# First keys of a cross-attention block split whole and spread by three engines, with the start of its programs reordered

## The chip, the cores and the metric

The kernel runs on all eight cores of one Trainium2 chip, each core on its own 1024 rows of x. The metric is the device time of the slowest core, in microseconds (us). The engines have these names: PE is TensorE, which multiplies matrices (PEld is its weight load), DVE is VectorE, ACT is ScalarE, POOL is GpSimd, and SP is SyncE, which here only issues transfers (DMA).

## The reference

For each of 4 batches of 2048 rows of width 512 (ctx has 154 keys, 16 heads of width 32):

```
n   = layernorm(x)
q, k, v = n Wq, ctx Wk, ctx Wv                    # per head
p   = softmax(where(mask == 0, -inf, q k^T / sqrt(32)))
x   = x + (p v) Wo^T
x   = x + mole(relu(mole(layernorm(x), W1)), W2)   # each mole: base product + gated low-rank experts
```

Everything is float32.

## The kernel before

A float32 operand of a large product is held as two parts, a rounded one (HI, made by ACT) and what is left of it (LO, made by DVE or POOL by a subtraction). Each product then takes three passes, HI·HI, HI·LO and LO·HI. So nearly every tile is first copied by ACT and then subtracted by another engine. `prepare(("xT", 0, c))` does this for quarter c of the transposed x, `prepare(("wk", g))` for the key weights of head group g, and `take(("K", g))` and `take(("Q", t, g, WHOLE))` for the key and query products of group g (4 heads each) and row half t.

The layernorm ahead of the queries is folded in: product M(g) gives the column means of Wq, `prepare(("centre", g))` subtracts them, and the row factor rstd is applied when scores are read. rstd comes from `prepare(("stats", t, s))` (three small DVE instructions) and `power` on POOL.

Attention is cut into 32 units u: unit u is row half u // 16, head group u % 16 // 4 and 128-row tile u % 4. For each unit, `score(u)` on PE makes the scores of four heads, `read_scores(u)` on DVE reads them (four instructions at L1147), `exps(u)` on ACT takes the exponentials, `normalise(u)` on POOL divides, and `transpose_probs` follows three units later. After unit u, each engine does the stages that the table PLAN lists at u. Every engine runs its own program strictly in its written order, with waits on semaphores. The table BEFORE lists the stages ahead of unit 0. So the order around the change is written by hand and nothing schedules it.

The first head group's keys are handled in their own way. `key_blocks(0)` names eight 32-row blocks of the tile `keys`, two for each head. ACT copies each block from PSUM (eight instructions) and DVE subtracts each (eight instructions). For groups 1 to 3 the whole product is split into `k_parts` (one ACT and one DVE instruction, 128x154 each), and SP moves the parts into the eight blocks by eight DMAs, for which `score` waits on `keys_placed[g]`.

`warm(n)` issues n small matmuls whose result nobody reads. SP issues the loads in one order at the start: Wq and Wk of group 0, ctx, four quarters of xT, the mask, row tile 0 of x, Wq and Wk of groups 1 to 3, the other row tiles, and then later weights (Wv, AR12, Bb).

ACT's program ahead of unit 0 is, in the code's words:

```
prepare(("ctx",)); prepare(("wk", 0)); prepare(("wq", 0))
for c in range(C): prepare(("xT", 0, c))
take(("K", 0)); take(("Q", 0, 0, WHOLE))
prepare(("wk", 1)); prepare(("wk", 2))
```

Of the kernel before, what the change touches and what calls it, by code (L numbers as in the profile page):

```python
# [44 lines left out]
Q = 32  # L45
# [12 lines left out]
def raw(ap):  # L58

    return ap.bitcast(F32)  # L60
# [5 lines left out]

BEFORE = [("M", 0), ("K", 0), ("Q", 0, 0, WHOLE), ("M", 1)]
PLAN = {
    0: [("K", 1)],
    1: [("K", 2)],  # L70
# [145 lines left out]
def build(nc, xT, x, ctx, mask, Wq, Wk, Wv, Wo, Wf, AR12, Bb, out):  # L216
    with ExitStack() as stack:
# [134 lines left out]
        keys_zeroed = sem("keys_zeroed")  # L352
        keys_placed = [sem(f"keys_placed{g}") for g in range(G)]
        zeros = sem("zeros")
        ident_step = sem("ident_step")
# [40 lines left out]
        PLACED = 2 * HG * 16  # L396

        def blocks(t, j):
            return t * FC + j + 1
# [20 lines left out]
        with nc.Block() as block:  # L420

            @block.sync
            def _(sp):
# [3 lines left out]
                for c in range(C):  # L427
                    sp.dma_start(xT_raw[:, LO, c, :], xT[0, :, c, :]).then_inc(xT0_loaded[c], 16)  # L428
                sp.dma_start(mask_in[:, 0, :, :], mask_rows[0]).then_inc(loaded["mask0"], 16)
                sp.dma_start(xrow0[:, 0, :], x_rows[0, :, 0, :]).then_inc(x0_loaded[0], 16)  # L430
                sp.dma_start(wq_raw[:, 1:G, LO, :, :], Wq[:, 1:G, :, :]).then_inc(loaded["wq123"], 16)
# [40 lines left out]
            def _(pe):  # L472
                def score(u):

                    t, g, s = u // UNITS, u % UNITS // SUB, u % SUB
                    if s == 0 and t == 0:
                        if g == 0:
                            pe.wait_ge(lo["K"], 1)
                        else:
                            pe.wait_ge(keys_placed[g], PLACED)  # L480
# [210 lines left out]
                stage(BEFORE[0])  # L691
                warm(11)
                pe.wait_ge(constants, 2)
                for a in BEFORE[1:]:
                    stage(a)
                for u in range(ALL_UNITS):
                    score(u)
                    if u >= LAG:
                        transpose_probs(u - LAG)
                    for a in stages(u):  # L700
                        stage(a)
# [81 lines left out]
            def _(act):  # L783
# [40 lines left out]
                def take(a):  # L824
# [26 lines left out]
                    if a[0] == "K":  # L851
                        g = a[1]
                        if g == 0:
                            act.wait_ge(keys_zeroed, 1)
                            for place, rows in key_blocks(0):
                                last = copy(place[:, HI, :], psum[rows, 0:KEYS])
                        else:

                            if g >= 3:
                                act.wait_ge(keys_placed[g - 2], PLACED)  # L860
                            last = copy(k_parts[:, g % 2, HI, :], psum[:, 0:KEYS])
                    elif a[0] == "Q":
# [13 lines left out]
                    elif a[0] == "X":  # L876
                        last = copy(xnT[:, HI, :, a[2] * P:(a[2] + 1) * P],
                                    psum[:, :].rearrange("p (c k) -> p c k", c=C))
                    last.then_inc(hi[a[0]], 1)

                def exps(u):
# [51 lines left out]
                prepare(("wk", 0))  # L933
                prepare(("wq", 0))
                for c in range(C):
                    prepare(("xT", 0, c))
                take(("K", 0))
                take(("Q", 0, 0, WHOLE))
# [53 lines left out]
            def _(dve):  # L992
# [90 lines left out]
                def take(a):  # L1083

                    if a[0] == "Z" or a[:2] == ("Y", 0) or (a[0] in ("Q", "PV", "Y") and a[3] == 0):
                        return
# [17 lines left out]
                    if a[0] == "K":  # L1104
                        if a[1] == 0:
                            for place, rows in key_blocks(0):
                                last = less(place[:, LO, :], psum[rows, 0:KEYS], place[:, HI, :])
                        else:
                            own = k_parts[:, a[1] % 2, :, :]
                            last = less(own[:, LO, :], psum[:, 0:KEYS], own[:, HI, :])  # L1110
                    elif a[0] == "Q":
# [12 lines left out]
                    elif a[0] == "X":  # L1124
                        cols = slice(a[2] * P, (a[2] + 1) * P)
                        last = less(xnT[:, LO, :, cols], psum[:, :].rearrange("p (c k) -> p c k", c=C),
                                    xnT[:, HI, :, cols])
                    last.then_inc(lo[a[0]], 1)

                def read_scores(u):  # L1130
# [100 lines left out]
                prepare(("wk", 0))  # L1231
                prepare(("wq", 0))
                for c in range(C):
                    prepare(("xT", 0, c))
                prepare(("mask", 0))
                take(("K", 0))
                prepare(("stats", 0, 0))
                take(("Q", 0, 0, WHOLE))
                for u in range(ALL_UNITS):
                    read_scores(u)  # L1240
                    if u > 0:
                        invert(u - 1)
                    for a in stages(u - 1):
                        take(a)
                    if u >= LAG:
                        probs_lo(u - LAG)
                    for a in PREPARE_LO.get(u, ()):
                        prepare(a)
# [40 lines left out]
            def _(pool):  # L1289
# [76 lines left out]
                nc.gpsimd.memset(raw(vals[:, :, :, :, :]), 0.0).then_inc(zeros, 1)  # L1366
                nc.gpsimd.memset(raw(ar[:, :, :]), 0.0).then_inc(zeros, 1)
                power(0, 0, 1)
                prepare(("wk", 1))
# [79 lines left out]
```

## Time and profile before

| what | value |
|---|---|
| median of 3 timed runs | 380.74 us (380.2 to 381.15) |
| profiled execution: span of the slowest core (core 4) | 377.8 us |
| profiled execution: spans of the eight cores | 372.2 to 377.8 us |
| PE busy | 358.2 us, 95% of the span |
| DVE, ACT, POOL busy | 186.3, 158.8, 98.3 us |
| DMA | 23.61 MB |

The profiled execution's own time is known as its span, from the first to the last instruction; what lies around the span isn't in the trace. The difference between the median of the timed runs and this span is 2.9 us. The busy share is a mean over stages: PE is nearly full over most of the span, but in the first 50 us it waits often.

### The profile page before, as it was taken

The page shows a single profiled execution, that of the slowest core. Times are in us where ns is not written, and L with a number is a line of the kernel's source. Part 1 is how long each engine was busy: PE and PEld are TensorE (multiplying, and loading weights), DVE is VectorE, ACT ScalarE, POOL GpSimd, SP SyncE. Part 2 cuts the span into 40 slices and gives each one's busy share as a digit, 9 for nine tenths or more (in the row PEclk, how much of TensorE's full clock was granted, in tenths as well). Part 3 has the DMA queues.
Part 4 walks back from the last instruction along what each step waited for, and adds up shares of the span by engine and source line. Part 5 has one row for each costly group of instructions (what it writes and reads, how often), then busy time and mean ns, then how long its engine had stood idle before and what let it go on. Part 6 is the DMA issues. An engine that isn't in the chain of part 4 may idle for free.

```text
span 377.8 us, 4918 instructions; the slowest of 8 cores (372.2 to 377.8 us)
## 1 busy us (share of the span) xinstructions
PE 358.2 (95%) x1690; PEld 288.5 (76%) x1690; DVE 186.3 (49%) x563; ACT 158.8 (42%) x457; POOL 98.3 (26%) x122
## 2 busy tenths in 40 slices
PE   7688898889999999999999999999999999999995
PEld 7566677667888877887878777877788778777774
DVE  4579998799887994424352523223431010101023
ACT  3647987989887797302232222222211010101010
POOL 9245767649657466000000000000000000000000
PEclk9988999899999999999999999999999999999998
DMA  7996205400003013007940000000030000000002
GB/s 127 287 304 136 54 10 180 155 0 2 1 3 105 8 23 147 0 0 212 333 180 0 0 3 0 0 2 0 0 113 0 0 2 0 0 2 0 0 2 111
DMA packets 12472, 23.61 MB, mean 62 GB/s; under 512 B 960, under 2 KB 3520, under 8 KB 11968
## 3 DMA queue, kind: packets, MB, share of 16 engines
q1 hardware_dynamic: 12448, 23.30, 20.6%
q8 instruction: 14, 0.23, 0.2%
q14 instruction: 10, 0.08, 0.1%
HBM read 20.25 MB, written 2.10 MB: 59 GB/s over the span
## 4 chain that ended last, share of the span: by engine, by line
PE 78%; DVE 11%; DMA 5%; SPq 2%; issue 2%; POOL 2%; DVEq 0%; ACT 0%; ACTq 0%
PE bank L636 24%; PE bank L673 23%; PE bank L573 16%; DVE probs L1147 4%; PE bank L655 4%; DMA wq_raw<-Wq 3%; PE bank L487 2%; PE bank L644 2%; PE bank L497 2%; DMA xT_raw<-xT 2%; DVE pT L995 1%; PE bank L551 1%; SPq L428 1%; DVE wq L995 1%; PE bank L611 1%
## 5 line engine op out<-in xcount | busy, mean ns | idle before, releaser
L1177 DVE SCALAR_TENSOR_TENSOR hid_pair<-bank,hid_pair 128x512 fp32r<-128x512 f32 x30 | 20.7, 691 | 123.8 <-ACT hid_pair L929 123.8
L929 ACT ACTIVATE hid_pair<-bank 128x512 fp32r<-128x512 f32 x30 | 17.8, 598 | 146.1 <-PE bank L644 146.1
L636 PE MATMUL bank<-xnT,wf_late 128*128 128x512 f32 x312 | 76.9, 394 | 0.0
L673 PE MATMUL bank<-wf_late,hid_pair 128*128 128x512 f32 x288 | 70.7, 392 | 0.0
L636 PEld LDWEIGHTS bank<-xnT,wf_late 128*128 128x128 f32 x312 | 58.5, 187 | 15.3
L673 PEld LDWEIGHTS bank<-wf_late,hid_pair 128*128 128x128 f32 x288 | 53.9, 188 | 12.1
L888 ACT ACTIVATE probs<-probs,neg_top 128x154 f32<-128x154 f32 x128 | 52.5, 415 | 7.5 <-DVE neg_top L1147 7.2
L1147 DVE CUSTOM_DVE_ANT_0 probs<-bank,bias,rstd 128x154 f32<-128x154 f32 x128 | 40.7, 374 | 9.9 <-PE bank L487 8.1
L1343 POOL TENSOR_TENSOR normed<-probs,inv_total 128x512 f32<-128x512 f32 x32 | 33.4, 1043 | 36.0 <-DVE inv_total L1156 34.0
L487 PE MATMUL bank<-keys,qT 128*128 128x308 f32 x128 | 27.5, 326 | 3.7 <-DVE neg_top L1147 1.9
L1293 POOL TENSOR_TENSOR rstd<-var_eps,minus_half 128x1 f32<-128x1 f32 x16 | 10.3, 645 | 79.3 <-DVE var_eps L1066 64.6
L487 PEld LDWEIGHTS bank<-keys,qT 128*128 128x128 f32 x128 | 20.7, 191 | 11.0 <-DVE neg_top L1147 6.7
L573 PE MATMUL bank<-xnT,wq 128*128 128x512 f32 x96 | 26.1, 421 | 2.6 <-DVE wq L995 1.5
L573 PE MATMUL bank<-pT,vals 128*128 128x512 f32 x96 | 26.5, 420 | 0.8 <-DVE pT L995 0.8
L888 ACT ACTIVATION_READ_ACCUMULATOR probs<-probs,neg_top 128x1 f32 x128 | 24.5, 191 | 0.0
L573 PEld LDWEIGHTS bank<-xnT,wq 128*128 128x128 f32 x96 | 18.5, 200 | 7.2 <-issue 3.2
L995 DVE TENSOR_TENSOR pT<-bank,pT 128x512 fp32r<-128x512 f32 x32 | 21.9, 683 | 2.7 <-ACT pT L785 2.5
L573 PE MATMUL bank<-wo,oT 128*128 128x512 f32 x96 | 23.0, 394 | 0.0
L573 PEld LDWEIGHTS bank<-pT,vals 128*128 128x128 f32 x96 | 18.1, 198 | 4.9 <-DVE pT L995 1.4
L573 PEld LDWEIGHTS bank<-wo,oT 128*128 128x128 f32 x96 | 17.7, 188 | 3.6
L785 ACT ACTIVATE pT<-bank 128x512 fp32r<-128x512 f32 x32 | 19.0, 594 | 2.9 <-PE bank L500 2.7
L497 PE MATMUL bank<-ident,normed 128*128 128x128 f32 x128 | 19.2, 272 | 0.0
(125 smaller groups left out, 498.5 us busy)
## 6 DMA issues: line engine op xcount, KB each, us to landing
wf_late_raw<-Wf SPq DMA_DIRECT2D x2, 2048.0 KB, 20.4
out<-xrow SPq DMA_DIRECT2D x8, 256.0 KB, 2.2
wf_late_raw<-Wf SPq DMA_DIRECT2D x1, 1536.0 KB, 12.3
xT_raw<-xT SPq DMA_DIRECT2D x4, 256.0 KB, 10.6
xrow<-x SPq DMA_DIRECT2D x4, 256.0 KB, 13.1
wv_raw<-Wv SPq DMA_DIRECT2D x1, 1024.0 KB, 18.0
xT_raw<-xT SPq DMA_DIRECT2D x1, 1024.0 KB, 6.9
wo_raw<-Wo SPq DMA_DIRECT2D x1, 1024.0 KB, 9.9
```

The source lines that it names most:

```text
L487: last = pe.matmul(score_bank[p][:, 0:PAIR], qT[:, g % 2, p, s * P:(s + 1) * P], keys[:, g, p, j, :], start=(j == HI), stop=(j == LO))
L497: pe.transpose(p_bank[u % 2][:, h * P:(h + 1) * P], normed[:, u % RING, h * P:(h + 1) * P], ident[:, :])
L573: last = pe.matmul(place[:, 0:cols], *pairs[n], start=(n == 0), stop=(n == len(pairs) - 1))
L636: pe.matmul(f1_bank[j % 2][:, :], wf(j, 0, i)[:, c * P:(c + 1) * P], xnT[:, k, c, :], start=(n == 0), stop=False)
L673: pe.matmul(y_bank[s][:, :], hid(j, i)[:, s * P:(s + 1) * P], wf(j, 1, k), start=(j == 0 and (i, k) == PARTS[0]), stop=False)
L785: return nc.scalar.activation(place, source, ACT.Copy)
L888: last = nc.scalar.activation(own, own, ACT.Exp, bias=neg_top[:, u % DEPTH, h:h + 1], scale=-1.0, accum_out=total[:, u % DEPTH, h:h + 1])
L929: nc.scalar.activation(hid(j, HI), f1_bank[j % 2][:, :], ACT.Relu).then_inc(h_hi, 1)
L995: return nc.vector.tensor_tensor(place, whole, raw(high), ALU.subtract)
L1147: last = nc.vector.tensor_tensor_reduce(out=probs[:, u % DEPTH, h, :], in0=score_bank[h // 2][:, cols], in1=bias[:, t, s, :], scale=rstd[: ...
L1177: nc.vector.scalar_tensor_tensor(out=hid(j, LO), in0=f1_bank[j % 2][:, :], scalar=0.0, in1=raw(hid(j, HI)), op0=ALU.max, op1=ALU.subtract) ...
L1343: nc.gpsimd.tensor_tensor(own[:, 0:HG * P].rearrange("p (h k) -> p h k", h=HG), probs[:, u % DEPTH, :, 0:P], inv.to_broadcast([P, HG, P]), ...
```

## The change

It has five parts, all at the start of the program.

1. The keys of group 0 are split whole: ACT writes the HI part and DVE the LO part of the 128x154 product into `k_parts`, as the other groups already do. Then three engines copy both parts at once into the eight blocks: ACT two blocks, DVE three, POOL three (each 32x2x154). `score(0)` waits for `key0_placed` (ACT, DVE) and `key0_pool`.
2. On ACT and DVE this stands ahead of the four quarters of xT, where the key work stood behind them.
3. M(1), which needs Wq of groups 1 to 3, goes behind `score(0)` on PE.
4. On DVE the mask's bias goes behind the first query split. The row statistics of tile 0 keep their place behind xT, but the eight key blocks that stood ahead of them are gone; and SP issues row tile 0 of x ahead of the mask.
5. The warming matmuls between M(0) and K(0) are 7 instead of 11, and 6 are added behind the first query product.

```diff
-BEFORE = [("M", 0), ("K", 0), ("Q", 0, 0, WHOLE), ("M", 1)]
+BEFORE = [("M", 0), ("K", 0), ("Q", 0, 0, WHOLE)]
 PLAN = {
-    0: [("K", 1)],
+    0: [("M", 1), ("K", 1)],
...
+        KEY0_ACT, KEY0_DVE, KEY0_POOL = (0, 4), (1, 3, 6), (2, 5, 7)
...
+                sp.dma_start(xrow0[:, 0, :], x_rows[0, :, 0, :]).then_inc(x0_loaded[0], 16)
                 sp.dma_start(mask_in[:, 0, :, :], mask_rows[0]).then_inc(loaded["mask0"], 16)
-                sp.dma_start(xrow0[:, 0, :], x_rows[0, :, 0, :]).then_inc(x0_loaded[0], 16)
...
                         if g == 0:
-                            pe.wait_ge(lo["K"], 1)
+                            pe.wait_ge(key0_placed, 2)
+                            pe.wait_ge(key0_pool, 3)
...
                 stage(BEFORE[0])
-                warm(11)
+                warm(7)
                 pe.wait_ge(constants, 2)
                 for a in BEFORE[1:]:
                     stage(a)
+                warm(6)
...
+                def place_keys0():
+                    act.wait_ge(keys_zeroed, 1)
+                    act.wait_ge(hi["K"], 1)
+                    act.wait_ge(lo["K"], 1)
+                    for n, (place, rows) in enumerate(key_blocks(0)):
+                        if n in KEY0_ACT:
+                            last = copy(place, raw(k_parts[rows, 0, :, :]))
+                    last.then_inc(key0_placed, 1)
...
                 prepare(("wq", 0))
+                take(("K", 0))
+                place_keys0()
                 for c in range(C):
                     prepare(("xT", 0, c))
-                take(("K", 0))
                 take(("Q", 0, 0, WHOLE))
...
+                pool.wait_ge(lo["K"], 1)
+                pool.wait_ge(constants, 3)
+                pool.wait_ge(zeros, 3)
+                for n, (place, rows) in enumerate(key_blocks(0)):
+                    if n in KEY0_POOL:
+                        nc.gpsimd.tensor_copy(place, raw(k_parts[rows, 0, :, :])).then_inc(key0_pool, 1)
+                        pool.wait_ge(key0_pool, KEY0_POOL.index(n) + 1)
                 power(0, 0, 1)
```

PE's program from the first warming matmuls to the score of unit 1, before (`mean_of` marks warming and M, `ctxT,wk` is K, `xnT,wq` is Q, `keys,qT` a score):

```order
L687 MATMUL bank<-mean_of 128x128 x6
L551 MATMUL bank<-wq_raw,mean_of 128x128 x4
L687 MATMUL bank<-mean_of 128x128 x11
L573 MATMUL bank<-ctxT,wk 128x256 x12
L573 MATMUL bank<-xnT,wq 128x512 x12
L551 MATMUL bank<-wq_raw,mean_of 128x384 x4
L487 MATMUL bank<-keys,qT 128x308 x4
L573 MATMUL bank<-ctxT,wk 128x256 x12
L487 MATMUL bank<-keys,qT 128x308 x4
```

The same place on PE in the changed program:

```order
L692 MATMUL bank<-mean_of 128x128 x6
L556 MATMUL bank<-wq_raw,mean_of 128x128 x4
L692 MATMUL bank<-mean_of 128x128 x7
L578 MATMUL bank<-ctxT,wk 128x256 x12
L578 MATMUL bank<-xnT,wq 128x512 x12
L692 MATMUL bank<-mean_of 128x128 x6
L492 MATMUL bank<-keys,qT 128x308 x4
L556 MATMUL bank<-wq_raw,mean_of 128x384 x4
L578 MATMUL bank<-ctxT,wk 128x256 x12
L492 MATMUL bank<-keys,qT 128x308 x4
```

The 128x384 rows (M(1)) moved from ahead of the first score to between it and K(1), and six warming matmuls took their place.

ACT's program from the weights of group 0 to the exponentials of unit 0, before:

```order
L785 ACTIVATE wq<-wq_raw 128x512
L785 ACTIVATE xnT<-xT_raw 128x512 x4
L785 ACTIVATE keys<-bank 32x154 x8
L785 ACTIVATE qT<-bank 64x512 x2
L785 ACTIVATE wk<-wk_raw 128x512 x2
```

The same place on ACT in the changed program:

```order
L791 ACTIVATE wq<-wq_raw 128x512
L791 ACTIVATE k_parts<-bank 128x154
L791 ACTIVATE keys<-k_parts 32x2x154 x2
L791 ACTIVATE xnT<-xT_raw 128x512 x4
L791 ACTIVATE qT<-bank 64x512 x2
L791 ACTIVATE wk<-wk_raw 128x512 x2
```

The key work moved ahead of xT and shrank from eight instructions to three; the weights of groups 1 and 2 still stand ahead of the first exponentials.

DVE's program from the weights of group 0 to the first score that it reads, in the changed program:

```order
L1008 TENSOR_TENSOR wq<-wq_raw,wq 128x512
L1008 TENSOR_TENSOR k_parts<-bank,k_parts 128x154
L1144 CAST keys<-k_parts 32x2x154 x3
L1008 TENSOR_TENSOR xnT<-xT_raw,xnT 128x512 x4
L1070 BN_STATS stats<-xrow_68 128x6
L1072 BN_AGGR moments<-stats 128x2
L1049 TENSOR_SCALAR var_eps<-moments 128x1
L1008 TENSOR_TENSOR qT<-bank,qT 64x512 x2
L1093 TENSOR_SCALAR bias<-mask_in 128x616
```

Before, the mask's bias and eight 32x154 subtractions into `keys` stood between the rows of xnT and the statistics.

## Rows read from the trace of the kernel before

**Rows 1.** Spans of the cores and their mean granted clock.

```profile
core 0: 377.4 us, clock 0.982
core 4: 377.8 us, clock 0.984
core 7: 372.2 us, clock 0.995
```

**Rows 2.** Chain that ended last, core 4: start us, us, what.

```profile
9.10 10.75 DMA wq_raw<-Wq
...
19.98 4.51 PE bank L551 x8
...
27.34 0.56 POOL rstd L1293
```

**Rows 3.** Timeline of DVE, core 4: start us, us, what [idle before <-releaser].

```profile
9.36 0.69 DVE L995 TENSOR_TENSOR wk<-wk_raw,wk 128x512 fp32r<-128x512 f32 x1
...
21.32 1.41 DVE L995 TENSOR_TENSOR qT<-bank,qT 64x512 fp32r<-64x512 f32 x2
...
27.93 0.38 DVE L1147 CUSTOM_DVE_ANT_0 probs<-bank,bias,rstd 128x154 f32<-128x154 f32 x1
...
29.22 0.29 DVE L995 TENSOR_TENSOR k_parts<-bank,k_parts 128x154 fp32r<-128x154 f32 x1
29.42 1.55 DVE L995 TENSOR_TENSOR wq<-wq_raw,wq 128x512 fp32r<-128x512 f32 x1
```

**Rows 4.** Timeline of DVE, core 0: the read of unit 1's scores.

```profile
26.45 0.38 DVE L1147 CUSTOM_DVE_ANT_0 probs<-bank,bias,rstd 128x154 f32<-128x154 f32 x1 [2.41 <-PE bank L487]
```

**Rows 5.** Timeline of core 7: q's first product; unit 1's score and its read.

```profile
11.53 4.23 PE L573 MATMUL bank<-xnT,wq 128*128 128x512 f32 x12
...
23.50 0.72 PE L487 MATMUL bank<-keys,qT 128*128 128x308 f32 x4
...
24.10 0.38 DVE L1147 CUSTOM_DVE_ANT_0 probs<-bank,bias,rstd 128x154 f32<-128x154 f32 x1 [0.91 <-PE bank L487]
```

**Rows 6.** Timeline of PE, core 4.

```profile
7.25 4.20 PE L687 MATMUL bank<-mean_of 128*128 128x128 f32 x22
...
14.01 3.02 PE L573 MATMUL bank<-xnT,wq 128*128 128x512 f32 x12 [1.14 <-DVE xnT L995]
...
24.91 1.59 PE L573 MATMUL bank<-ctxT,wk 128*128 128x256 f32 x12
...
31.12 4.55 PE L573 MATMUL bank<-xnT,wq 128*128 128x512 f32 x12 [1.30 <-DVE wq L995]
...
39.38 0.84 PE L487 MATMUL bank<-keys,qT 128*128 128x308 f32 x4 [1.17 <-DMA keys<-k_parts]
```

**Rows 7.** Timeline of PE, core 0: the same stretch.

```profile
11.30 1.66 PE L573 MATMUL bank<-ctxT,wk 128*128 128x256 f32 x12 [0.17 <-DVE wk L995]
...
17.79 2.82 PE L551 MATMUL bank<-wq_raw,mean_of 128*128 128x384 f32 x8 [2.03 <-DMA wq_raw<-Wq]
...
23.15 2.64 PE L573 MATMUL bank<-ctxT,wk 128*128 128x256 f32 x12 [1.54 <-POOL wk L1301]
...
38.08 1.39 PE L487 MATMUL bank<-keys,qT 128*128 128x308 f32 x4 [2.85 <-DMA keys<-k_parts]
```

**Rows 8.** Timeline of ACT, core 4.

```profile
12.52 2.70 ACT L785 ACTIVATE xnT<-xT_raw 128x512 fp32r<-128x512 f32 x4 [2.67 <-DMA xT_raw<-xT]
...
17.54 1.21 ACT L785 ACTIVATE qT<-bank 64x512 fp32r<-64x512 f32 x2
...
28.55 0.30 ACT L785 ACTIVATE k_parts<-bank 128x154 fp32r<-128x154 f32 x1
```

**Rows 9.** Timeline of POOL, core 4.

```profile
23.40 2.52 POOL L1301 TENSOR_TENSOR wk<-wk_raw,wk 128x512 fp32r<-128x512 f32 x2 [1.47 <-ACT wk L785]
```

**Rows 10.** Stretches of 2 us, core 4, then core 0: engines, PEclk, DMA share, GB/s.

```profile
22.00:24.00 2.00, 2.00 (x6) 1.09 (x4) 0.69 (x1) 1.15 (x2) 0.60 (x1) 0.50 0.95 328
...
40.00:42.00 2.00, 2.00 (x7) 1.65 (x6) 1.59 (x8) 1.43 (x6) 1.33 (x3) 0.50 0.00 0
```

More of the change, by code:

```diff
@@ L353, in build @@
         keys_placed = [sem(f"keys_placed{g}") for g in range(G)]
+        key0_placed, key0_pool = sem("key0_placed"), sem("key0_pool")
         zeros = sem("zeros")
@@ L852, in take @@
                         g = a[1]
[L853 to L861, printed above, removed]
+                        if g == 2:
+                            act.wait_ge(key0_placed, 2)
+                            act.wait_ge(key0_pool, 3)
+                        if g >= 3:
+                            act.wait_ge(keys_placed[g - 2], PLACED)
+                        last = copy(k_parts[:, g % 2, HI, :], psum[:, 0:KEYS])
                     elif a[0] == "Q":
@@ L1083, in take @@
                 def take(a):
-                    if a[0] == "Z" or a[:2] == ("Y", 0) or (a[0] in ("Q", "PV", "Y") and a[3] == 0):
+                    if a[0] in ("Z", "M") or a[:2] == ("Y", 0) or (a[0] in ("Q", "PV", "Y") and a[3] == 0):
                         return
@@ L1104, in take @@
                     if a[0] == "K":
[L1105 to L1110, printed above, removed]
+                        own = k_parts[:, a[1] % 2, :, :]
+                        last = less(own[:, LO, :], psum[:, 0:KEYS], own[:, HI, :])
                     elif a[0] == "Q":
@@ L1128, in take, with place_keys0 @@
                     last.then_inc(lo[a[0]], 1)
+                def place_keys0():
+                    dve.wait_ge(keys_zeroed, 1)
+                    dve.wait_ge(lo["K"], 1)
+                    for n, (place, rows) in enumerate(key_blocks(0)):
+                        if n in KEY0_DVE:
+                            last = nc.vector.tensor_copy(place, raw(k_parts[rows, 0, :, :]))
+                    last.then_inc(key0_placed, 1)
                 def read_scores(u):
@@ L1232, in _ @@
                 prepare(("wq", 0))
+                take(("K", 0))
+                place_keys0()
                 for c in range(C):
                     prepare(("xT", 0, c))
-                prepare(("mask", 0))
-                take(("K", 0))
                 prepare(("stats", 0, 0))
                 take(("Q", 0, 0, WHOLE))
+                prepare(("mask", 0))
                 for u in range(ALL_UNITS):
@@ L1367, in _ @@
                 nc.gpsimd.memset(raw(ar[:, :, :]), 0.0).then_inc(zeros, 1)
+                pool.wait_ge(keys_zeroed, 1)
+                pool.wait_ge(hi["K"], 1)
+                pool.wait_ge(lo["K"], 1)
+                pool.wait_ge(constants, 3)
+                pool.wait_ge(zeros, 3)
+                for n, (place, rows) in enumerate(key_blocks(0)):
+                    if n in KEY0_POOL:
+                        nc.gpsimd.tensor_copy(place, raw(k_parts[rows, 0, :, :])).then_inc(key0_pool, 1)
+                        pool.wait_ge(key0_pool, KEY0_POOL.index(n) + 1)
                 power(0, 0, 1)
```

## The prediction

> **What bounds the kernel now.** I read the spans of the cores first: the slowest is core 4 with 377.8 us, core 0 follows with 377.4, and core 7 needs 372.2 [rows 1]. The metric is the slowest core, so a gain on core 4 alone counts only until core 0 is the slowest. The sum below is made against these spans; the timed runs have a median of 380.74, and I add the difference of 2.9 us back at the end.
>
> Then I read the chain that ended last, over the first 30 us. On core 4 it waits for the load of Wq of groups 1 to 3, which lands at 19.85 (9.10 + 10.75), then for M(1), which takes 4.51 us, then for the scores of unit 0, the row statistics of tile 1 and their rstd on POOL [rows 2]. That leads to the first read of unit 1's scores at 27.93 [rows 3]. I take this read as the marker of the start phase. Span less marker is 349.9 us on core 4, 377.4 − 26.45 = 350.9 on core 0 and 372.2 − 24.10 = 348.1 on core 7 [rows 1, 3, 4, 5]. So what follows the marker is nearly one length on every core, and the 2.8 us between these cores come later, from other causes; one of them is priced below. The change acts ahead of the marker. The question is how far the marker moves, on core 4 and on core 0.
>
> **The score of unit 0.** Today it stands behind M(1), which ends at 24.5 [rows 2]. In the changed order it needs only q and the keys. On core 4:
>
> - Seven warming matmuls take 7/11 of 4.20, so they end at 9.9 [rows 6]; K(0) needs Wk's LO part, which ends at 9.36 + 0.69 = 10.05 [rows 3]. K(0) runs from 10.1 and takes 1.66, as on core 0 [rows 7]: 11.8.
> - The split takes 0.30 on ACT [rows 8] and 0.29 on DVE [rows 3], with a little handover: 12.5. Then ACT copies two blocks of 308 elements a partition. No row shows this copy. It lies between the 0.30 of 154 elements and the 0.67 of 512 (2.70/4) [rows 8]; between these points a line gives 0.46, so I take 0.45 each, 0.9 in all (bounds 0.6 to 1.35). xT begins at 13.4 instead of 12.52.
> - xT takes 2.70, the last LO part 0.69, and q's last quarter 3.02/4: q ends at about 17.6 [rows 3, 6, 8]. It ended at 17.0 before, so q gets later by 0.6. That is the price of putting keys ahead of x.
> - q's split costs 0.6 on ACT (1.21/2) and 1.41 on DVE [rows 3, 8]: 19.6. In that time PE does the six warming matmuls. The statistics lie ahead of DVE's split, while ACT is still at q; the mask's bias behind it lies beside the score.
>
> So unit 0's scores are complete at about 20.3 and M(1) follows. If it runs as on core 0, where it takes 2.82 [rows 7], it ends at 23.1. Removed are four warming matmuls, eight ACT copies and eight DVE subtractions; added are six warming matmuls and three small copies on POOL, which has nothing to do there until rstd.
>
> **Where the gain ends.** The next thing on PE is K(1), and it needs the LO part of wk of group 1. POOL makes that from 23.40 to 24.66 (2.52/2), because ACT must wait for the load of Wk of groups 1 to 3 [rows 9]. The change doesn't touch this load. K(1) starts at 24.91 today [rows 6], and can start at 24.8 at best. So some 4 us on unit 0's scores buy 0.1 us on K(1). K(1) takes 1.59 [rows 6], and from the start of the score to the first read there are 0.6 us [rows 5]: the marker can stand at 27.0 on core 4. POOL's rstd of tile 1 must be there by then. It follows the two wk subtractions, which end at 25.92 [rows 9], and takes 0.56 [rows 2]: 26.5, if the statistics, no longer behind the first read, are early. If the row tile came no earlier than it is used now, there would be no gain; I take the early end. The gain at the marker is 0.9 us on core 4 (bounds 0 and 0.9).
>
> On core 0 the same steps run later. K(0) starts at 11.30 already with eleven warming matmuls, since it waits for wk [rows 7], so fewer of them bring nothing and PE idles instead. K(0) ends at 12.96; 1.6 us for split and spread, 2.70 for xT, 0.7 and 0.75 as above put q's end at 18.8, its split at 20.8, the scores at 21.4, and M(1)'s end at 24.2. K(1) started at 23.15 there [rows 7]; now it would wait for M(1) until 24.15. But it took 2.64 against 1.59 on core 4, at half clock after an idle time of 1.54. At full clock the marker is 24.15 + 1.59 + 0.6 = 26.3, against 26.45 [rows 4]. So core 0 gains 0.1 us, or nothing.
>
> **A shared port.** DVE's subtraction of wq takes 1.55 us at 29.42, when POOL is at work too, where the same shape took 0.69 at 9.36 [rows 3]. If POOL's three copies get into xT's LO parts in this way, they cost up to 0.86 there. By the Trainium skill's "SBUF — State Buffer", section "SBUF: two separate sides", DVE and GpSimd share a pair of ports as an exclusive lock, and a DVE instruction with two SBUF inputs blocks fully. By that rule the three engines' spread is partly one after the other, and the sum on core 0 would be later by up to that 0.86. The trace agrees with a slower DVE, and doesn't say which port. Core 4 has 1.6 us to spare there (M(1)'s end at 23.1 against 24.66), core 0 none; I take no loss in the sum and keep the 0.86 for the range.
>
> **Given back later.** M(1) ran at a granted clock of 0.50, that is 1.2 of 2.4 GHz [rows 10], after an idle time, and q of group 1 took 4.55 after 1.30 us of idle time [rows 6]. If PE runs at full clock there, it comes earlier to unit 4's score, which waits for the DMA of group 1's keys: 1.17 us on core 4, but 2.85 on core 0 [rows 6, 7]. After that longer wait, core 0 ran at 0.50 [rows 10], and it is the core with the longest remainder, 350.9. If core 4 now waits as core 0 does, it takes over that remainder: 27.0 + 350.9 = 377.9, and the gain at its marker is gone. If it keeps its own, it ends at 27.0 + 349.9 = 376.9.
>
> **The sum.** Core 4: 376.9 to 377.9. Core 0: 26.3 + 350.9 = 377.2 without a loss, and up to 1.2 more if q's product runs at half clock, as on core 7 (4.23 against 3.02) [rows 5, 6]. I take 377.8 for the slowest of them, the middle of core 0's bounds and the upper part of core 4's. That is no change: 377.8 + 2.9 = 380.7 us.
>
> **The rivals.**
>
> 1. *Forecast: no change (chance 0.50).* The load of wk and then M(1) hold K(1), and the slowest core ends within 0.3% (1.1 us, about what a measurement of this kernel can tell from no change).
> 2. *Faster (0.24).* Both cores gain at the marker, and PE's fuller start spares the later half-clock stretches too. With core 7's remainder, core 4 would end at 27.0 + 348.1 = 375.1; with half of the way there 376.5, or 379.4 us timed. For it speaks that PE has less idle time from 17 to 24; against it, that core 0's loss comes from a wait for a DMA that the change leaves alone.
> 3. *Slower: M(1) becomes what K(1) waits for (0.26).* Between K(0) and q, PE now idles from 12.96 to about 15.2 on core 0, where q used to follow K(0) at once. If the clock falls there, q ends later by 1.2 (core 7's case); if M(1) too runs at half clock it adds 4.51 − 2.82 = 1.7 [rows 2, 7]. Then the marker on core 0 is at 27.5 to 29.2, and the slowest core ends at 378.4 to 380.1: 381.3 to 383.0 timed. It decides from where q ends on core 0 later than 20 or so, which puts the marker 1.1 us later than today. For it speaks the idle time that the new order makes; against it, the six warming matmuls just ahead of the score. The Trainium skill's "TensorE: Matmul & The Clock Gate", part "The HAM clock gate", says that the throttled clock is the default and only activity releases it. By that rule four warming matmuls fewer and a longer idle time ahead of q speak for this case; M(1)'s 4.51 after an idle time agrees with it.
>
> **Range and chances.** The low end takes half of the second case, 379.2; the high end the third up to 382.5, which leaves out M(1) and q both at half clock with POOL's 0.86 on top. Faster by over 0.3%: 0.24; within: 0.50; slower: 0.26.
>
> **What would show it.** Right: unit 0's scores read at about 20.4 on core 4; K(1) within 0.3 us of where POOL's first wk subtraction ends, or of M(1)'s end on cores whose wk lands early; the marker near 27 on the slow cores and later than before on the fast ones, whose spans come closer to the slowest. Wrong: if K(1) waits for neither; if q's end gets later by over 2 us; or if the marker moves on every core by the same amount and the remainder doesn't stay as it is.

## The result: slower by 0.64%

The changed kernel takes 383.7 us (median of 20 runs) against 380.85 for the kernel before (20 runs beside it). The ratio is 1.0064 [1.0046, 1.0082]. The forecast was no change at 380.7, with a range up to 382.5, so the prediction was wrong. The same kernel measured once more (experiment 5) gave 381.16 against 379.18, a ratio of 1.004 [1.0017, 1.0062]. The sign is the same in both. Every ratio and mean span here leaves out runs in which the cores of one die ran at a lower clock and the time was some per cent longer, such as one of these 20 (411.57).

The spans of three cores in the profile after, which answer to [rows 1]:

```profile
core 1: 378.2 us, clock 0.986
...
core 3: 378.8 us, clock 0.979
core 4: 381.5 us, clock 0.969
```

Two things are mixed here. Cores 0 to 3 are one die, and their slowest is 378.8, 1.4 above core 0's 377.4, the slowest of that die before [rows 1]. Cores 4 to 7 lose more, and part of it for a reason of their own, which two stretches of core 4's trace show (engines' busy time, then PEclk, DMA share, GB/s):

```profile
160.00:164.00 4.00, 4.00 (x20) 3.29 (x19) 2.44 (x4) 2.12 (x4) 0.00 (x0) 1.00 0.00 0
...
182.00:186.00 4.00, 4.00 (x17) 3.35 (x16) 1.67 (x6) 0.72 (x2) 0.93 (x1) 0.81 1.02 331
```

A granted clock of 0.81 in the middle of the kernel stands in this profile alone, on cores 4 to 7 at the same time, and in none of the other eleven profiles of this study. It makes longer what follows the marker (the first read of unit 1's scores): span less marker is 350.0, 348.6, 348.1 and 350.2 on cores 0 to 3, and 354.2, 352.3, 351.5 and 354.7 on cores 4 to 7. Experiment 5 shows that the change is slower without it. So I look for the cause ahead of the marker, where the change acts.

The chain that ended last on core 4, at the start (start us, us, what), answers to [rows 2]:

```profile
10.62 1.69 PE bank L578 x12
12.33 0.31 ACT k_parts L791
12.66 0.33 DVE k_parts L1008
...
13.10 0.46 ACT keys L791
13.57 0.46 ACT keys L791
...
14.05 0.64 ACT xnT L791
...
14.72 0.70 DVE xnT L1008
...
15.56 4.59 PE bank L578 x12
```

Before, the chain began with the load of Wq and with M(1) [rows 2]. Now it is one line from Wk's load through K(0), the split on ACT, the split on DVE, ACT's two copies, and the first HI and LO parts of xT, to q. From the end of K(0) to the first product of q nothing is left for PE. PE's timeline on core 4 (start us, us, what [idle before <-releaser]) answers to [rows 6]:

```profile
15.56 4.58 PE L578 MATMUL bank<-xnT,wq 128*128 128x512 f32 x12 [3.26 <-DVE xnT L1008]
19.97 1.50 PE L692 MATMUL bank<-mean_of 128*128 128x128 f32 x12
...
22.65 2.74 PE L556 MATMUL bank<-wq_raw,mean_of 128*128 128x384 f32 x8
24.93 1.88 PE L578 MATMUL bank<-ctxT,wk 128*128 128x256 f32 x12
```

The idle time ahead of q was 1.14 before [rows 6] and is 3.26 now, and q takes 4.58 where it took 3.02. So q ends at 20.14 against 17.03 (14.01 + 3.02): 3.1 us later. M(1) ends at 25.39 by its row, and K(1) stands directly behind it, without an idle time (neighbouring products overlap in these rows by some tenths, here from 24.93 to 25.39; the six warming matmuls stand there as x12 and M(1)'s four as x8). On core 1, which lost most of cores 0 to 3, the same happens later and worse:

```profile
11.85 1.95 PE L578 MATMUL bank<-ctxT,wk 128*128 128x256 f32 x12
17.06 5.46 PE L578 MATMUL bank<-xnT,wq 128*128 128x512 f32 x12 [3.26 <-DVE xnT L1008]
...
25.04 2.74 PE L556 MATMUL bank<-wq_raw,mean_of 128*128 128x384 f32 x8
27.32 1.88 PE L578 MATMUL bank<-ctxT,wk 128*128 128x256 f32 x12
```

Stretches of 2 us on core 1 show the clock. PE is idle in the first, and q begins in the second:

```profile
14.00:16.00 2.00, 0.00 (x0) 0.00 (x0) 1.57 (x4) 1.49 (x4) 1.18 (x3) 0.97 1.08 362
16.00:18.00 2.00, 0.94 (x2) 0.84 (x3) 1.78 (x3) 1.75 (x4) 0.21 (x1) 0.50 0.94 257
```

After 3.26 us without a matmul q runs on this core at a granted clock of 0.50, that is 1.2 of 2.4 GHz. On core 0, after the same idle time, the clock stays at 1.00 from 14 to 18. The idle time is 3.26 on every core in this profile and 3.26 or 3.27 in that of experiment 5. q took 3.04 on four of these 16 cores and 4.39 to 5.46 on twelve.

DVE on core 4 answers to [rows 3]:

```profile
13.09 1.28 DVE L1144 CAST keys<-k_parts 32x308 fp32r<-32x308 f32 x3
14.72 2.50 DVE L1008 TENSOR_TENSOR xnT<-xT_raw,xnT 128x512 fp32r<-128x512 f32 x4 [0.34 <-ACT xnT L791]
...
22.23 1.49 DVE L1093 TENSOR_SCALAR bias<-mask_in 128x616 bf16<-128x616 int32 x1
23.76 0.38 DVE L1164 CUSTOM_DVE_ANT_0 probs<-bank,bias,rstd 128x154 f32<-128x154 f32 x1
...
27.25 0.38 DVE L1164 CUSTOM_DVE_ANT_0 probs<-bank,bias,rstd 128x154 f32<-128x154 f32 x1 [0.60 <-PE bank L492]
```

ACT on the same core, to [rows 8]:

```profile
13.10 0.93 ACT L791 ACTIVATE keys<-k_parts 32x308 fp32r<-32x308 f32 x2 [0.47 <-DVE k_parts L1008]
14.05 2.19 ACT L791 ACTIVATE xnT<-xT_raw 128x512 fp32r<-128x512 f32 x4
20.17 1.21 ACT L791 ACTIVATE qT<-bank 64x512 fp32r<-64x512 f32 x2 [3.92 <-PE bank L578]
21.40 1.15 ACT L791 ACTIVATE wk<-wk_raw 128x512 fp32r<-128x512 f32 x2
```

And POOL, to [rows 9]:

```profile
13.20 1.51 POOL L1393 CAST keys<-k_parts 32x308 fp32r<-32x308 f32 x3 [1.78 <-ACT k_parts L791]
...
22.11 2.73 POOL L1319 TENSOR_TENSOR wk<-wk_raw,wk 128x512 fp32r<-128x512 f32 x2 [3.17 <-ACT wk L791]
```

POOL's wk waits for ACT, and on this core ACT isn't waiting for the load: it goes from q's split (20.17 + 1.21) straight on to wk at 21.40. On core 4 the marker is at 27.25 (27.93 before). On the eight cores it moved from 26.45, 25.22, 25.60, 27.51, 27.93, 24.38, 23.89 and 24.10 to 24.28, 29.64, 27.75, 28.58, 27.25, 24.93, 26.37 and 26.36. The mean goes from 25.6 to 26.9.

### The profile page after: what moved, and what is told of

Its sections match the earlier page's. It is cut to its first block, busy times and chain, and to the rows that moved or that the text cites. A ratio compares the mean times of both kernels' runs of the same rounds, so it can differ in the third digit from the quotient of the medians.

```text
span 381.5 us, 4925 instructions; the slowest of 8 cores (374.3 to 381.5 us)
## 1 busy us (share of the span) xinstructions
PE 361.6 (95%) x1694; PEld 293.6 (77%) x1694; DVE 185.0 (48%) x559; ACT 157.6 (41%) x452; POOL 100.0 (26%) x125
## 4 chain that ended last, share of the span: by engine, by line
PE 82%; DVE 9%; DMA 4%; issue 2%; POOL 1%; ACT 1%; DVEq 0%; SPq 0%; ACTq 0%; POOLq 0%
PE bank L641 24%; PE bank L678 23%; PE bank L578 20%; PE bank L660 4%; DVE probs L1164 3%; PE bank L492 3%; PE bank L502 2%; PE bank L649 2%; DMA wk_raw<-Wk 2%; DMA xT_raw<-xT 2%; DVE pT L1008 1%; PE bank L616 1%; PE bank L608 1%; DVE wq L1008 1%; DVE qT L1008 1%
## 5 line engine op out<-in xcount | busy, mean ns | idle before, releaser
L641 PEld LDWEIGHTS bank<-xnT,wf_late 128*128 128x128 f32 x312 | 59.2, 190 | 15.2
L578 PE MATMUL bank<-xnT,wq 128*128 128x512 f32 x96 | 27.7, 441 | 5.1 <-DVE xnT L1008 3.3
L578 PE MATMUL bank<-pT,vals 128*128 128x512 f32 x96 | 28.0, 439 | 0.7 <-DVE pT L1008 0.5
L578 PEld LDWEIGHTS bank<-xnT,wq 128*128 128x128 f32 x96 | 19.7, 213 | 9.9 <-issue 5.7
L578 PEld LDWEIGHTS bank<-pT,vals 128*128 128x128 f32 x96 | 19.2, 211 | 5.0 <-DVE pT L1008 1.3
```

Of the source, the lines that this page charges most:

```text
L578: last = pe.matmul(place[:, 0:cols], *pairs[n], start=(n == 0), stop=(n == len(pairs) - 1))
L641: pe.matmul(f1_bank[j % 2][:, :], wf(j, 0, i)[:, c * P:(c + 1) * P], xnT[:, k, c, :], start=(n == 0), stop=False)
```

## The experiments

They were timed in three groups, each on a chip of its own and beside the kernel before, whose median was 379.65 (experiments 1 to 4), 379.18 (5 to 7) and 379.45 (8 to 10). Beside the ratio, which goes by the slowest core, I give the mean span of all eight cores over the runs that the ratio compares. It is 374.8 for the kernel before in all three groups, so I compare it between groups too; its standard error is 0.1 to 0.2.

**1. Keys behind x again.** The changed kernel, with part 2 of the change undone on ACT and DVE:

```diff
-                take(("K", 0))
-                place_keys0()
                 for c in range(C):
                     prepare(("xT", 0, c))
+                take(("K", 0))
+                place_keys0()
```

> The changed kernel with one part undone: on ACT and DVE the key split and its spread stand behind the four quarters of xT again (still split whole and spread by three engines). Theory START (PE idles 3.3 us between K(0) and q, q's product then runs at half clock, M(1) behind the score comes late and K(1) waits for it): q follows K(0) within 1.5 us and takes 3.0 to 3.4 us on at least six cores, its end moves from 17.2 to 22.5 back to 15 to 17.5 us, K(1) starts where POOL's first wk subtraction ends on most cores, and the first read of unit 1 is at 24 to 27 us on every core; ratio to the kernel before 0.996 to 1.001. Theory LATER (the loss lies behind the start, in the stretch from 167 to 195 us where the four cores of one die ran at a granted clock of 0.81): the start may get better, but the ratio stays at 1.005 or above.

Measured: 379.32, ratio 0.9998 [0.9979, 1.0018]; mean span 374.4, 2.6 below the 377.0 of the whole change (experiment 5). PE on core 0:

```profile
11.75 3.15 PE L578 MATMUL bank<-xnT,wq 128*128 128x512 f32 x12
...
18.46 2.74 PE L556 MATMUL bank<-wq_raw,mean_of 128*128 128x384 f32 x8
22.49 1.67 PE L578 MATMUL bank<-ctxT,wk 128*128 128x256 f32 x12 [1.29 <-POOL wk L1319]
```

q follows K(0) without an idle time here (on three cores with 0.5 to 0.9), M(1) is done at 21.20, and K(1) waits for POOL's wk on six cores; on the other two it stands directly behind M(1). The markers are 23.73 to 26.38. q still took 4.1 to 4.5 on three cores. So the loss comes with the order in which keys stand ahead of x, and the rest of the change together brings nothing that can be measured.

**2. M(1) ahead of the score again.** The changed kernel, with the table as before and without the six warming matmuls behind q:

```diff
-BEFORE = [("M", 0), ("K", 0), ("Q", 0, 0, WHOLE)]
+BEFORE = [("M", 0), ("K", 0), ("Q", 0, 0, WHOLE), ("M", 1)]
...
-    0: [("M", 1), ("K", 1)],
+    0: [("K", 1)],
...
-                warm(6)
```

> The changed kernel with M(1) ahead of the first score again, in the place of the six warming matmuls behind q. Theory START: q's product still runs at half clock on most cores (5.5 or 4.6 us), but M(1) runs while ACT and DVE split q, so K(1) starts 1.5 to 2 us earlier on the cores where it waited for M(1); the first read of unit 1 at 24 to 28 us; ratio 1.000 to 1.004. Theory LATER: ratio 1.005 or above with the start better by the same amount.

Measured: 380.67, ratio 1.0028 [1.0004, 1.0053]; mean span 376.2. PE on core 0:

```profile
16.13 4.59 PE L578 MATMUL bank<-xnT,wq 128*128 128x512 f32 x12 [3.26 <-DVE xnT L1007]
...
24.12 1.66 PE L578 MATMUL bank<-ctxT,wk 128*128 128x256 f32 x12 [0.26 <-POOL wk L1318]
```

ACT on the same core:

```profile
21.98 1.15 ACT L790 ACTIVATE wk<-wk_raw 128x512 fp32r<-128x512 f32 x2
```

q is as slow as in the whole change (4.46 to 5.46 on six cores), but M(1) no longer stands behind q's split, and K(1) waits for POOL again on seven cores. POOL in turn waits for ACT, which on six cores goes from q's split to wk without waiting for the load: so the late q holds K(1) by this way too. Of the 2.2 us of mean span that the change costs, 0.8 go with M(1)'s place (and the six warming matmuls) and 1.4 stay.

**3. Warming matmuls between K(0) and q.** The changed kernel with the idle time filled:

```diff
-                for a in BEFORE[1:]:
-                    stage(a)
+                stage(BEFORE[1])
+                warm(14)
+                stage(BEFORE[2])
```

> The changed kernel with 14 more warming matmuls between K(0) and q, which fill the idle time of 3.3 us. Theory START: q's product takes 3.0 us on nearly every core where it took 4.6 to 5.5 us, q ends 1.5 to 2.4 us earlier there, and K(1) follows by the same amount until it meets POOL's wk subtraction; ratio 0.999 to 1.003. If q's length had another cause than the idle time (its operands, DVE's pace), it would stay at 4.6 to 5.5 us. Theory LATER: ratio 1.005 or above.

Measured: 379.53, ratio 0.9999 [0.9976, 1.0021]; mean span 375.3. PE on core 7:

```profile
14.63 3.29 PE L692 MATMUL bank<-mean_of 128*128 128x128 f32 x28
18.05 3.04 PE L578 MATMUL bank<-xnT,wq 128*128 128x512 f32 x12
...
23.60 2.74 PE L556 MATMUL bank<-wq_raw,mean_of 128*128 128x384 f32 x8
25.89 1.89 PE L578 MATMUL bank<-ctxT,wk 128*128 128x256 f32 x12
```

This is the run that tells the clock from the order: keys still stand ahead of x, and only PE's idle time is filled. q starts 3.26 behind K(0)'s end on five cores, as without the filling, and later on three (3.60 to 4.12), where the warming matmuls themselves were slower (4.05 to 4.57 against 3.29). Its operands are made at the same pace (xT's LO parts in 2.50). Yet q took 3.04 or 3.05 on all eight cores, and the loss in the ratio is gone. K(1) still stands behind M(1) on six cores, and 0.5 us of mean span is left (375.3 against 374.8); by this measure the half clock was worth 1.7 (377.0 against 375.3). In the one profile the mean marker, 26.5, is only 0.3 earlier than in experiment 5, as K(0) happened to begin 0.5 later; the 1.7 rests on the mean spans.

**4. M(1) behind the score alone.** The kernel before with this one part of the change:

```diff
-BEFORE = [("M", 0), ("K", 0), ("Q", 0, 0, WHOLE), ("M", 1)]
+BEFORE = [("M", 0), ("K", 0), ("Q", 0, 0, WHOLE)]
...
-    0: [("K", 1)],
+    0: [("M", 1), ("K", 1)],
...
-                    if a[0] == "Z" or a[:2] == ("Y", 0) or (a[0] in ("Q", "PV", "Y") and a[3] == 0):
+                    if a[0] in ("Z", "M") or a[:2] == ("Y", 0) or (a[0] in ("Q", "PV", "Y") and a[3] == 0):
```

The last pair only lets DVE pass over M(1) in the table.

> The kernel before with one part alone: M(1) behind the first score. Theory START: the first score now waits for the eight key blocks on DVE and q's split (22.7 us on the slowest core, 21.0 on the next) and M(1) follows it, so K(1) starts at 24.5 to 26.5 us on every core instead of 21.8 to 24.9, and the first read of unit 1 is 1 to 2.5 us later on the cores whose weights land early and up to 1 us later on the slowest; ratio 1.001 to 1.005. If M(1)'s place were harmless, K(1) would stay where it was, ratio 1.000 or less.

Measured: 380.85, ratio 1.0038 [1.0016, 1.0059]; mean span 376.9. PE on core 3:

```profile
21.26 1.51 PE L487 MATMUL bank<-keys,qT 128*128 128x308 f32 x4 [5.02 <-DVE qT L995]
22.57 4.84 PE L551 MATMUL bank<-wq_raw,mean_of 128*128 128x384 f32 x8
26.95 1.88 PE L573 MATMUL bank<-ctxT,wk 128*128 128x256 f32 x12
```

The wait for the split keys and queries, which M(1) used to fill, leaves PE idle for 5.02, and now M(1) is the product at half clock: 3.79 to 5.12 on the eight cores. K(1) starts at 26.95, although POOL's first wk subtraction ended at 22.78. The mean marker is 28.4 against 25.6; of these 2.8, an estimate of 1.6 is the clock (M(1) less its 2.82 at full clock [rows 7], on the mean of the cores), and the rest M(1)'s later place. So the mechanism of the change shows here at another product, and this part alone costs as much as the whole (376.9 and 377.0).

**5. The changed kernel once more.** No edit: the kernel of the result again, to see whether the 0.81 of cores 4 to 7 made the difference.

> The changed kernel once more, unchanged, beside the next two on one chip. Theory START: the ratio to the kernel before is 1.003 to 1.008 again, with q's product at 4.5 to 5.5 us on at least five cores and unit 1's first read at 26 to 30 us on those, whether or not any core shows a granted clock of 0.81 later. Theory LATER: where no core shows 0.81 the ratio is 1.000 to 1.002.

Measured: 381.16, ratio 1.004 [1.0017, 1.0062]; mean span 377.0, 2.2 above the kernel before. Here no stretch shows 0.81. PE on core 5:

```profile
16.42 5.46 PE L578 MATMUL bank<-xnT,wq 128*128 128x512 f32 x12 [3.26 <-DVE xnT L1008]
```

The theory that the loss came from the middle of the kernel falls. Span less marker is 349.6 on the mean here and 349.4 in the kernel before, while the mean marker is 26.8 against 25.6: what this profile lost, it lost ahead of the marker. In the first measurement cores 0 to 3 had a mean span of 377.2, as in this one, but cores 4 to 7 had 379.5 against 376.7. So the 1.0064 has a part in it that belongs to that die in that measurement. How large it is in the ratio stays open, as I have no spans core by core of the kernel before from there; its median was 380.85 there and 379.2 to 379.7 beside the experiments.

**6. Keys behind x, eleven warming matmuls.** Experiment 1 and `warm(11)` as in the kernel before:

```diff
-                warm(7)
+                warm(11)
...
-                take(("K", 0))
-                place_keys0()
                 for c in range(C):
                     prepare(("xT", 0, c))
+                take(("K", 0))
+                place_keys0()
```

> The changed kernel with the keys behind xT on ACT and DVE and eleven warming matmuls between M(0) and K(0) as before (six behind q kept). Theory START: without the shorter warming, K(0) takes 1.7 us and q 3.0 to 3.4 us on at least seven cores (with the keys behind xT alone, K(0) took 2.9 on one core and q 4.1 to 4.5 on three); unit 1's first read follows POOL's wk subtraction on every core, at 24 to 26.5 us; ratio 0.995 to 0.999. If the shorter warming was harmless, it is as with the keys behind xT alone, 1.000.

Measured: 378.16, ratio 0.9973 [0.9947, 0.9999]; mean span 374.1. PE on core 3:

```profile
12.98 3.02 PE L578 MATMUL bank<-xnT,wq 128*128 128x512 f32 x12
...
23.34 1.66 PE L578 MATMUL bank<-ctxT,wk 128*128 128x256 f32 x12 [1.06 <-POOL wk L1319]
```

q is at full clock on seven cores, M(1) on all, and K(1) waits for POOL's wk everywhere. The markers are 23.31 to 25.43, on the mean 24.3. Whether the four warming matmuls that experiment 1 lacks were worth anything isn't shown: the mean spans are 374.4 there, 374.1 here and 374.5 in experiment 10, the same kernel again.

**7. Wk of groups 1 to 3 first.** Experiment 6, and in SP's order Wk and row tile 1 ahead of Wq, with M(1) behind K(1) and the preparations moved to match:

```diff
-                sp.dma_start(wq_raw[:, 1:G, LO, :, :], Wq[:, 1:G, :, :]).then_inc(loaded["wq123"], 16)
                 sp.dma_start(wk_raw[:, 1:G, LO, :, :], Wk[:, 1:G, :, :]).then_inc(loaded["wk123"], 16)
                 sp.dma_start(xrow0[:, 1, :], x_rows[0, :, 1, :]).then_inc(x0_loaded[1], 16)
+                sp.dma_start(wq_raw[:, 1:G, LO, :, :], Wq[:, 1:G, :, :]).then_inc(loaded["wq123"], 16)
...
-    0: [("M", 1), ("K", 1)],
-    1: [("K", 2)],
+    0: [("K", 1)],
+    1: [("M", 1), ("K", 2)],
```

> The kernel with the keys behind xT and eleven warming matmuls, and now Wk of groups 1 to 3 and row tile 1 of x loaded ahead of Wq of groups 1 to 3, with M(1) behind the score of unit 1 and the centring of Wq of group 1 behind the reads of unit 1. Theory START, in which the load of Wk holds K(1) once M(1) does not: Wk lands 2.5 to 3 us earlier, K(1) starts 1.5 to 3 us earlier than without the exchange and unit 1's first read is at 22 to 25 us; what follows the read gets longer by 0 to 1 us, since wq of group 1 is ready later; ratio 0.991 to 0.998. If the load does not hold K(1), its start stays within 0.5 us and the ratio at 0.997 to 1.000.

Measured: 379.43, ratio 0.9984 [0.9953, 1.0015]; mean span 374.0. PE on core 4:

```profile
19.42 1.67 PE L578 MATMUL bank<-ctxT,wk 128*128 128x256 f32 x12 [0.64 <-POOL wk L1319]
...
37.39 1.39 PE L492 MATMUL bank<-keys,qT 128*128 128x308 f32 x4 [5.08 <-DMA keys<-k_parts]
39.50 4.48 PE L578 MATMUL bank<-xnT,wq 128*128 128x512 f32 x12
```

A stretch of 4 us on the same core, ahead of that wait, with the DMA share next to last:

```profile
26.00:30.00 4.00, 3.51 (x17) 2.77 (x16) 3.93 (x16) 2.20 (x10) 2.39 (x4) 1.00 1.04 168
```

The load of wk did hold K(1): it now starts at 18.4 to 20.8, 2.8 us earlier on the mean than in experiment 6. The markers are 21.58 to 23.95, 1.8 earlier, as the read now waits for POOL's rstd on six cores. But unit 4's score waits for group 1's keys, 0.58 to 5.08 on the eight cores; they go by DMA while the later weights still fill the DMA engines (share 1.04). After its wait core 4 runs q of group 2 at half clock (4.48); on the eight cores it took 3.0 to 4.7. Unit 4 is read at 34.7 to 38.4 as in experiment 6 (36.1 to 38.4), and little is left of the gain (mean span 374.0 against 374.1).

**8. Keys behind x, M(1) ahead of the score.** Experiment 6 with experiment 2's table and without `warm(6)`:

```diff
-BEFORE = [("M", 0), ("K", 0), ("Q", 0, 0, WHOLE)]
+BEFORE = [("M", 0), ("K", 0), ("Q", 0, 0, WHOLE), ("M", 1)]
...
-    0: [("M", 1), ("K", 1)],
+    0: [("K", 1)],
...
-                warm(7)
+                warm(11)
...
-                warm(6)
```

> The version with the keys behind xT and eleven warming matmuls, now with M(1) ahead of the first score again, in the place of the six warming matmuls behind q. It tells what M(1)'s new place is worth by itself once the keys do not stand ahead of x. If it is worth something: on cores whose Wq of groups 1 to 3 lands late M(1) runs at half clock again (4.5 us) and unit 1's first read comes 0.5 to 1 us later; ratio 0.998 to 1.001, above that of the version with M(1) behind the score (0.9973). If it is worth nothing, since the load of Wk holds K(1) in both, the two ratios agree within 0.001.

Measured: 379.83, ratio 1.0014 [0.999, 1.0037]; mean span 374.9. PE on core 3:

```profile
18.79 4.27 PE L556 MATMUL bank<-wq_raw,mean_of 128*128 128x384 f32 x8 [3.75 <-DMA wq_raw<-Wq]
```

With M(1) next behind q, PE waits for Wq's load and M(1) falls to half clock on four cores (4.27 to 4.51), as in the kernel before. By mean span M(1) behind the score looks like the better place where q is early and six warming matmuls stand between: 374.9 here against 374.5 beside it (experiment 10) and 374.1 in experiment 6. The intervals of the ratios overlap, so it isn't shown.

**9. Warming matmuls ahead of unit 4 too.** Experiment 6 and nine more warming matmuls on PE where it waits for group 1's keys, into another PSUM bank:

```diff
-                warm(7)
+                warm(11)
...
+                    if u == 3:
+                        pe.wait_ge(lo["M"], G)
+                        warm(9, pv_bank)
```

> The version with the keys behind xT and eleven warming matmuls, with nine warming matmuls more behind K(3), in the time in which PE waits for the keys of group 1 ahead of unit 4's score. It tells whether that idle time is what makes the stretch behind the marker longer on some cores (348 against 350 to 352 us). If so: q of group 2 takes 3.0 us on every core instead of up to 5.5, span less marker is within 348 to 349.5 us on most cores, ratio 0.992 to 0.996. If the half clock there hangs on something else, q of group 2 stays slow on several cores and the ratio at 0.997.

Measured: 378.27, ratio 0.9966 [0.9941, 0.999]; mean span 374.0. PE on core 0:

```profile
34.08 2.17 PE L692 MATMUL bank<-mean_of 128*128 128x128 f32 x18
...
38.66 3.05 PE L578 MATMUL bank<-xnT,wq 128*128 128x512 f32 x12
```

q of group 2 takes 3.04 or 3.05 on every core. Yet the mean span is hardly shorter than in the same kernel without the filling (374.1 and 374.5 in experiments 6 and 10). Three cores have span less marker of 351 to 352, and on five the clock falls at 64 to 72 us, where it fell on two and four cores in experiments 6 and 10. So the wait that was filled isn't the only one; that it causes the later ones isn't shown. The ratio is the lowest of the ten, 0.34% below the kernel before with an interval clear of 1, and clear of the changed kernel's; from experiments 6 and 10 it can't be told apart.

**10. Experiment 6 once more.** No other edit; run beside 8 and 9.

> The version with the keys behind xT and eleven warming matmuls once more, as the measure for the other two runs of this call. Theory START: ratio 0.995 to 0.999 again; K(1) where POOL's wk subtraction ends on all cores and q at 3.0 to 3.4 us on at least six.

Measured: 378.57, ratio 0.999 [0.996, 1.0021]; mean span 374.5. Experiment 6's gain is not firm: its own interval ends at 0.9999, and this one holds 1.

## Why the prediction was wrong

**The step that failed: the idle time ahead of q and what it costs.** The text had PE idle "from 12.96 to about 15.2 on core 0", 2.2 us. Its own terms, 1.6 for split and spread, 2.70/4 for the first HI part and 0.7 for the first LO part, add up to 3.0 and to 15.9; the 15.2 left the LO part out. The chain after shows 3.26: the terms were right, and the rest is handovers of 0.01 to 0.14 each. But the larger miss is what I did with it. q's end came 3.1 us later on core 4, past the 2 us that the text had set as its sign of being wrong. The sum let q run at its full 3.02 on core 4; on core 0 it took the middle of nothing and the 1.2 of core 7 [rows 5], and the half clock as a whole went into a rival at 0.26. It happened on six cores of eight, and cost 1.5 to 2.4 (4.58 and 5.46 against 3.04). By size that fits the loss at the marker: q is longer than 3.04 by 1.5 on the mean of the eight cores (1.3 in experiment 5), and the mean marker came 1.3 later (1.2). Experiment 3 puts its worth at 1.7 us of mean span, and with the idle time filled the loss in the ratio is gone.

**On core 4 by terms.** q was to end at 17.6 and ended at 20.14. Of these 2.5 us, 0.5 come from K(0) (it ended at 12.30 and not at 11.8), 0.5 from the idle time and 1.56 from the clock. By that sum the score, the mask and M(1) move too: M(1) ends at 25.39 and not at 23.1.

**What holds K(1).** The forecast was POOL's wk, or M(1) on cores whose wk lands early. In fact it was M(1) on all eight cores, even on core 4, where POOL's first part was done at 23.48 (22.11 + 2.73/2). Beside it stands one thing that the text left out: ACT does q's split ahead of wk, so on six cores a late q makes POOL's wk later than the load would (on cores 0 and 5 ACT still waits for the load). In experiment 2, with M(1) out of the way, this is what K(1) waits for on five cores. On core 4 the marker came to 27.25 against 27.0 forecast, but by another path, with wk earlier than assumed and M(1) later; that agreement says nothing for the sum.

**Two cores for eight.** I summed cores 4 and 0 because they were the slowest of one execution. Core 0 had its Wk early this time (K(0) at 9.21 against 11.30) and gained 2.2 at the marker. Core 1, not looked at, had K(0) at 11.85 and lost 4.4. Which core has the late load changes from run to run; that q runs at half clock on most cores does not (six of eight in both profiles of the change).

**Rival 3** names the mechanism and the sign, and its band of 381.3 to 383.0 holds experiment 5's ratio (380.74 × 1.004 = 382.3, which the stated range up to 382.5 holds as well); the first one's (383.2) is just above. One half of it didn't happen: M(1) ran at 2.74 on every core, with six warming matmuls and the score just ahead of it. In experiment 4, which has no such matmuls and the old key work, it took 3.79 to 5.12; but directly behind q in experiment 2 it took 2.74 to 3.14 without them, so that the six are the reason isn't shown. The low end of the range was summed a little wrong (half of the second case is 379.4, not 379.2); nothing rests on it. The rule that I set beside this rival, in the Trainium skill's "TensorE: Matmul & The Clock Gate", part "The HAM clock gate", is that the throttled clock is the default and activity releases it; the trace agrees, with 0.50 in q behind an idle time of 3.26, and experiment 3's 3.04 behind warming matmuls. The same 3.26 left q at 3.04 on four of 16 cores, so the idle time alone doesn't settle it, and what does stays open here.

**The spread by three engines.** ACT's two copies were priced at 0.9 and took 0.93, and the split went nearly as costed (0.31 and 0.33 against 0.30 and 0.29). POOL's copies took nothing from xT: on core 4 they ended at 14.71, and DVE's first LO part began at 14.72. DVE's three copies (1.28) and POOL's three (1.51) lay side by side from 13.09 to 14.71, where one after the other they would have needed 2.79. DVE lost time beside POOL elsewhere, at the mask's bias that the change had moved: 1.49 us beside POOL's wk subtractions, 0.47 before. That put the read of unit 0 at 23.76 on core 4 and not at 20.4, together with the late q. PE doesn't wait for that read ahead of K(1), so this is no part of the loss.

**Given back later.** As the cause of a loss this theory fell with experiment 5. As a reason why gains ahead of the marker don't reach the end, it fits two runs: in experiment 7 the 1.8 us were all but gone by unit 4, and in experiment 9 a wait that was filled at 36 us left half clock at 64 to 72 on five cores. On the mean of the cores span less marker is 349.1 to 349.7 in ten of the twelve profiles; experiment 7 (351.5) and the 0.81 of the first measurement (351.2) are the other two.

## What to carry to other kernels

When an edit puts a chain of small steps between two products that used to follow each other, sum the idle time that PE gets from all of the handovers, and then price the next product at its half-clock duration wherever the trace shows one after a wait as long; here that was 3.26 us of idle time and 1.4 to 2.4 us more on 12 of 16 cores. Make the sum for the core whose loads land last, whichever core that is, and ask in the same way what the engine that is late next (ACT with wk behind q's split) holds up. Matmuls whose result nobody reads, put where PE would wait, took most of the loss back (1.7 of 2.2 us of mean span), while an earlier start alone (experiment 7) only moved the wait.

## What the hardware showed that I had not expected

- The same instruction on the mask, 128x616 int32 to bf16 on DVE, took 0.47 or 0.48 in the kernel before, on every core, and 1.49 beside POOL's subtraction of wk, on six cores of eight after the change. On the two other cores, where it ran ahead of that subtraction, it stayed at 0.48.
- Four cores of one die had a granted clock of 0.81 at the same time, while PE was fully busy (4.00 of 4.00 in the stretches shown), and cores 0 to 3 did not. It came in one profile of twelve, and what brought it stays open.
- The same product behind the same idle time, to within 0.01 us, took 3.04 us on four cores and 4.39 to 5.46 on twelve; the granted clock in it was 1.00 on one of the four (core 0) and 0.50 on one of the twelve (core 1).
